# Opening of a cross-attention stage: own tokens picked on TensorE, constants loaded a stage earlier, some work reordered

### Which function is being tuned?

```python
x = _layernorm(x + attn_abc(x, ...))                      # stage one
x = _layernorm(x + xattn(x, ctx_2048, ...))               # stage two
x = _layernorm(x + ffn(x, ...))                           # stage three

def xattn(h, cond):                                       # 8 groups of 2 query heads, 128 wide, 1601 context rows
    ln_out = _ln(h, ln_w, ln_b)
    q, qx, k, v = (_fp8_linear_pertensor(ln_out, w, w_scale, in_scale) for each)
    kx, vx = split(cond @ w_kv_x.T)                       # f32
    q, k, qx, kx = (_ln(t) over the 128 of a head)
    core, xout = _gqa(q, k, v), _gqa(qx, kx, vx)          # softmax(q k / sqrt(d)) v
    catq = _div_clamp_fp8(concat(core, xout), proj_smooth)
    return catq @ wproj.T * (proj_in_scale * proj_w_scale)
```

### What was edited?

The seven small constants of stage two are loaded in stage one. TensorE multiplies the normalised rows with a diagonal choice (`select`, the identity times 0 or 1) instead of turning a third tile, and signals the own part by itself. Group 0's values are made and copied after the last two context projections of group 1, in another bank; ScalarE rounds group 1's own weights after them. VectorE takes the self maximum ahead of two context sums, the self sum ahead of the second row maximum, and picks the tokens of the residual in group 0. GpSimd scales group 1 later and splits its own part in two halves, one ahead of group 0's self normalisation and one behind it.

```diff
@@ stage one, sync
                 elif i == KD:
                     load_group(sp, wb, dram, 1)
+                    for n in CONSTS:
+                        sp.dma_start(wb[n][:], dram[n]).then_inc(wb["consts_in"], 16)
@@
+CONSTS = {"own_tile": [P, TT], "ln_w": [P, KD], "ln_b": [P, KD], "in_scales": [P, KD, len(QUANT)], "ln_params": [P, 8],
+          "smooth": [P, GROUPS, 4], "proj_scales": [P, 2]}
@@
+def low_own_half(pool, wb, g, kd):
+
+    heads, _ = PARTS["own"]
+    pool.wait_ge(wb["hi_own"], g + 1)
+    low = pool.tensor_tensor(wb["w"][1][:, kd, heads], wb["raw"][g % 2][:, kd, heads], wb["w"][0][:, kd, heads].bitcast(F32), ALU.subtract)
+    if kd == KD - 1:
+        low.then_inc(wb["split_own"], 1)
@@ order of the banks
-        small("X", 0, 3), small("V", 0), small("X", 1, 3)
+        small("X", 0, 3), small("X", 1, 3)
+        order.append((("V", 0), 3))
@@ stage two, sync
-            sp.dma_start(own[:], dram["own_tile"]).then_inc(s["own_in"], 16)
-            for n, dst in (("ln_w", lnw), ("ln_b", lnb), ("in_scales", inv), ("ln_params", ln), ("smooth", inv_smooth), ("proj_scales", pscale)):
-                sp.dma_start(dst[:], dram[n]).then_inc(s["consts_in"], 16)
@@ gpsimd
-            scale_group(pool, wb, 1)
             x_roots(0, 0)
             low_group(pool, wb, 1, "ctx")
             qk_roots(0)
             x_roots(0, 1)
+            scale_group(pool, wb, 1)
             x_roots(1, 0)
-            low_group(pool, wb, 1, "own")
+            low_own_half(pool, wb, 1, 0)
@@
                 last.then_inc(s["norm_self"], 1)
                 if g == 0:
+                    low_own_half(pool, wb, 1, 1)
                     x_roots(1, 1)
@@ scalar
-                sl.wait_full(act, "HT")
+                act.wait_ge(s["own_turned"], 1)
                 act.wait_ge(s["consts_ready"], 1)
                 for n, (src, y, first) in enumerate(((slice(T, NX), y_own, 0), (slice(0, T), y_all, 2))):
+                    if n:
+                        sl.wait_full(act, "HT")
+                    width = src.stop - src.start
                     for kd in range(KD):
-                        last = act.activation(hT[:, kd, src], flat(at("HT"))[:, kd * NX + src.start:kd * NX + src.stop], ACT.Identity, bias=lnb[:, kd:kd + 1], scale=lnw[:, kd:kd + 1])
+                        last = act.activation(hT[:, kd, src], flat(at("HT"))[:, 512 * n + kd * width:512 * n + (kd + 1) * width], ACT.Identity, bias=lnb[:, kd:kd + 1], scale=lnw[:, kd:kd + 1])
@@
             qk_turned(0)
+            x_drained(1, 2)
+            x_drained(1, 3)
             first_values_copied()
             high_group(act, wb, 1, "own")
-            x_drained(1, 2)
-            x_drained(1, 3)
@@ vector
+            def own_selection():
+
+                dve.wait_ge(wb["consts_in"], 16 * len(CONSTS))
+                for t in range(TT):
+                    last = dve.tensor_scalar(select[:, t], ident[:], own[:, t:t + 1], 1.0, ALU.mult, ALU.mult)
+                last.then_inc(s["own_ready"], 1)
@@
             x_stats(0, 0)
+            own_selection()
             layernorm_rows(dve, nm, LN_INNER, xn, x_res, mv, rstd)
-            dve.wait_ge(nm["normed"], rows_normed(LN_INNER))
-            dve.wait_ge(s["own_in"], 16)
-            own_tokens(0, xn, xn_part, xn[:, TT])
-            dve.wait_ge(s["consts_in"], 16 * 6)
@@
             qk_split(0)
-            own_tokens(1, x_res, picked, x_own[:, 0])
-            x_stats(1, 2)
-            x_stats(1, 3)
             for g in range(GROUPS):
                 f, more, project = g + 1, g + 1 < GROUPS, 0 < g < GROUPS - 1
                 self_max(g)
+                if g == 0:
+                    x_stats(1, 2)
+                    x_stats(1, 3)
                 row_max(g, 0, 0)
+                if g == 0:
+                    self_sum(g)
                 row_max(g, 0, 1)
                 row_max_joined(g, 0)
-                self_sum(g)
+                if g:
+                    self_sum(g)
                 row_max(g, 1, 0)
                 if g == 0:
                     x_normed(1, 0)
@@
                 if more:
                     row_sums(g)
+                if g == 0:
+                    own_tokens()
                 if more:
                     inputs_stats(f)
@@ tensor, rows_turned
                 pe.wait_ge(s["own_ready"], 1)
+                pe.wait_ge(nm["normed"], rows_normed(LN_INNER))
                 sl.wait_free(pe, "HT")
+                ps = flat(at("HT"))
                 for kd in range(KD):
-                    for t in range(TT + 1):
-                        m = pe.transpose(flat(at("HT"))[:, (kd * (TT + 1) + t) * P:(kd * (TT + 1) + t + 1) * P], xn[:, t, kd * P:(kd + 1) * P], ident[:])
+                    for t in range(TT):
+                        m = pe.matmul(ps[:, kd * P:(kd + 1) * P], xn[:, t, kd * P:(kd + 1) * P], select[:, t], start=t == 0, stop=t == TT - 1)
+                m.then_inc(s["own_turned"], 1)
+                for kd in range(KD):
+                    for t in range(TT):
+                        m = pe.transpose(ps[:, 512 + (kd * TT + t) * P:512 + (kd * TT + t + 1) * P], xn[:, t, kd * P:(kd + 1) * P], ident[:])
                 sl.filled(m, "HT")
@@
             qk_turned(0)
-            first_values()
             x_projected(1, 2)
             x_projected(1, 3)
+            first_values()
```

More of the change, by code:

```diff
@@ L753, in attention_two @@
         ident, neg_half, to_integer, from_integer = (const[n] for n in ("ident", "neg_half", "to_integer", "from_integer"))
-        ln, inv_smooth, pscale = sb("ln_params", [P, 8]), sb("inv_smooth", [P, GROUPS, 4]), sb("pscale", [P, 2])
-        lnw, lnb, inv, own = sb("lnw", [P, KD]), sb("lnb", [P, KD]), sb("inv_scales", [P, KD, 4]), sb("own_tile", [P, TT])
+        own, lnw, lnb, inv, ln, inv_smooth, pscale = (wb[n] for n in CONSTS)
         qk_stats, qk_mv, qk_rstd = sb("qk_stats", [P, 6, 6]), sb("qk_mv", [P, 6, 2]), sb("qk_rstd", [P, 6])
@@ L767, in attention_two @@
         start = flat(probs_x)
-        xn = start[:, 0:3 * D].rearrange("p (t d) -> p t d", t=TT + 1)
+        xn = start[:, 0:TT * D].rearrange("p (t d) -> p t d", t=TT)
         hT = start[:, 3 * D:6 * D].rearrange("p (k n) -> p k n", k=KD)
-        picked, xn_part = start[:, 6 * D:7 * D], start[:, 7 * D:8 * D]
+        select = start[:, 6 * D:7 * D].rearrange("p (t n) -> p t n", t=TT)
         y_all, e_all = (views(start[:, c0:c0 + 2 * D].bitcast(BF16)) for c0 in (8 * D, 10 * D))
@@ L773, in attention_two @@
         y_own, e_own = (views(ff_raw[:, c0:c0 + D].bitcast(BF16)) for c0 in (6 * D, 7 * D))
-        names = ("consts_in own_in wp_in wp_hi_done wp_split memsets consts_ready pad_set qk_copied qk_stat qk_eps "
+        names = ("wp_in wp_hi_done wp_split memsets consts_ready pad_set qk_copied qk_stat qk_eps "
                  "qk_rms qk_centred qk_normed qk_turned q_hi qk_lo x_squared x_copied x_summed x_eps x_rms x_normed kx_hi "
@@ L778, in attention_two @@
                  "rounded_s rounded_x rounded_v part_ready own_ready hT_ready y_ready rounded ff_in ff_abs ff_inv ff_wide "
-                 "ff_done had_in had_copied first_qk")
+                 "ff_done had_in had_copied first_qk own_turned")
         s = {n: sem("b_" + n) for n in names.split()}
@@ L1265, in output_added, with own_tokens @@
                                                     op0=ALU.mult, op1=ALU.add), "PJ", g)
[L1267 to L1271, removed]
+            def own_tokens():
+                dve.tensor_scalar(x_own[:, 0], x_res[:, 0], own[:, 0:1], 1.0, ALU.mult, ALU.mult).then_inc(s["part_ready"], 1)
+                dve.wait_ge(s["part_ready"], 1)
+                dve.scalar_tensor_tensor(out=x_own[:, 0], in0=x_res[:, 1], scalar=own[:, 1:2], in1=x_own[:, 0], op0=ALU.mult, op1=ALU.add).then_inc(s["own_ready"], 1)
+            def own_selection():
[3 more added lines that the diff above has]
+                last.then_inc(s["own_ready"], 1)
             def ternary_scale():
@@ L1354, in _ @@
                 if g:
+                    if g == 1:
+                        dve.wait_ge(s["own_ready"], 2)
                     output_added(g - 1)
@@ L1875, in program @@
                   "mean": sm("w_mean", [P, KD])}
-            wb.update({n: sem("w_" + n) for n in ("in0", "in1", "scaled", "mean_step", "centred", "hi_own", "hi_ctx", "split_own", "split_ctx")})
+            wb.update({n: sm("c_" + n, shape) for n, shape in CONSTS.items()})
+            wb.update({n: sem("w_" + n) for n in ("consts_in", "in0", "in1", "scaled", "mean_step", "centred", "hi_own", "hi_ctx", "split_own", "split_ctx")})
             attention_abc(nc, sem, x_res, c, wb, const, dram)
```

### What does the profiler show before the change?

One profiled execution on the slowest core, in us unless ns is written; L12 is line 12 of the kernel. 1 busy time (PEld: TensorE's weight loads), 2 busy tenths in 40 slices (PEclk: granted clock), 3 DMA queues, 4 the chain that ended last, 5 costly groups with the idle time before them and its releaser, 6 DMA issues. The chain is left out here.

```text
span 432.7 us, 6862 instructions; the slowest of 8 cores (429.1 to 432.7 us)
## 1 busy us (share of the span) xinstructions
PE 377.5 (87%) x2572; PEld 346.5 (80%) x2572; DVE 289.8 (67%) x586; ACT 251.5 (58%) x449; POOL 228.7 (53%) x225
## 2 busy tenths in 40 slices
PE   1998899998858787899999999999999999979392
PEld 1988788997857786789899899899899899968251
DVE  2175759767667887758768768669669665653554
ACT  3435364452413746777677687678868877684122
POOL 1444839462834425678738737737737733733030
PEclk9999999999868899999999999999999999999766
DMA  7740470801003122004106006001321301010000
GB/s 194 235 158 0 152 242 1 245 2 48 2 0 100 51 94 100 2 2 171 73 1 211 34 0 238 8 0 51 109 87 50 121 11 42 0 48 2 0 0 14
DMA packets 7376, 31.34 MB, mean 72 GB/s; under 512 B 2096, under 2 KB 2224, under 8 KB 5040
## 3 DMA queue, kind: packets, MB, share of 16 engines
q1 hardware_dynamic: 7344, 30.91, 21.3%
HBM read 30.77 MB, written 0.13 MB: 71 GB/s over the span
## 5 line engine op out<-in xcount | busy, mean ns | idle before, releaser
L139 PE MATMUL b_slot<-wb_hi,ctx_features_hi 128*128 128x256 f32 (+1 forms) x208 | 62.5, 301 | 1.1 <-PEq L156 1.1
L140 PE MATMUL b_slot<-wb_lo,ctx_features_hi 128*128 128x256 f32 (+1 forms) x208 | 59.1, 284 | 0.0
L141 PE MATMUL b_slot<-wb_hi,ctx_features_lo 128*128 128x256 f32 (+1 forms) x208 | 58.7, 282 | 0.0
L1516 PE MATMUL b_slot<-pT,vx 128*128 128x256 f32 (+1 forms) x208 | 50.0, 379 | 0.0
L727 POOL TENSOR_TENSOR wb_lo<-wb_raw,wb_hi 128x1536 fp32r<-128x1536 f32 (+1 forms) x16 | 39.3, 2464 | 19.0 <-ACT wb_hi L721 19.0
L1516 PEld LDWEIGHTS b_slot<-pT,vx 128*128 128x128 f32 (+1 forms) x208 | 38.1, 190 | 3.8
L1231 DVE TENSOR_REDUCE mxp<-b_slot 128x1 f32<-128x800 f32 (+1 forms) x32 | 31.0, 986 | 15.1 <-PE b_slot L141 14.9
L139 PEld LDWEIGHTS b_slot<-wb_hi,ctx_features_hi 128*128 128x128 f32 (+1 forms) x208 | 39.0, 188 | 1.6 <-issue 1.3
L1034 ACT ACTIVATE probs_cross<-b_slot,mxx 128x800 f32<-128x800 f32 (+1 forms) x32 | 29.4, 926 | 17.8 <-DVE mxx L1235 17.4
L140 PEld LDWEIGHTS b_slot<-wb_lo,ctx_features_hi 128*128 128x128 f32 (+1 forms) x208 | 38.9, 187 | 0.6
L141 PEld LDWEIGHTS b_slot<-wb_hi,ctx_features_lo 128*128 128x128 f32 (+1 forms) x208 | 39.0, 188 | 0.0
(11 more groups left out here) (306 smaller groups left out, 1182.2 us busy)
## 6 DMA issues: line engine op xcount, KB each, us to landing
wb_raw<-dram_w_group SPq DMA_DIRECT2D x8, 1024.0 KB, 9.3
vg_raw<-dram_abc_vg SPq DMA_DIRECT2D x4, 1024.0 KB, 8.0
wp_raw<-dram_w_proj SPq DMA_DIRECT2D x8, 512.0 KB, 4.3
sqk_raw<-dram_abc_sqk SPq DMA_DIRECT2D x3, 768.0 KB, 5.6
wo_raw<-dram_abc_wo SPq DMA_DIRECT2D x4, 512.0 KB, 4.9
ff_raw<-dram_w_gate SPq DMA_DIRECT2D x2, 1024.0 KB, 6.4
ff_raw<-dram_w_up SPq DMA_DIRECT2D x2, 1024.0 KB, 7.1
ff_raw<-dram_w_down SPq DMA_DIRECT2D x2, 1024.0 KB, 6.6
```

Of the source, the lines that this page charges most:

```text
L139: pe.matmul(out, lh, rh, start=first, stop=False, **kw)
L140: pe.matmul(out, lh, rl, start=False, stop=False, **kw)
L141: return pe.matmul(out, ll, rh, start=False, stop=last, **kw)
L1516: last = pe.matmul(at("OX", g)[:, 0, 0:2 * P], vx[g % 2][0:r, t], pT[m % 2][0:r, i], start=t == 0, stop=t == CT - 1)
```

### How long did it take before?

| | us |
|---|---|
| median of 3 runs | 434.8 (433.32 to 435.08) |
| the profiled execution's time | 434.38 |
| its span, slowest core | 432.7 |
| TensorE busy | 377.5 (87%) |
| VectorE busy | 289.8 (67%) |
| ScalarE busy | 251.5 (58%) |
| GpSimd busy | 228.7 (53%) |

### What happened to the run time?

Slower: a run takes 0.71% more time than it did.

The changed kernel takes 437.02 us (436.27 to 438.29, 6 runs) against 434.47 us before (433.32 to 435.08, 6 runs). The ratio is 1.0071, with a 95% interval of 1.0056 to 1.0087: slower by 0.7%. The forecast was 434.3 us with a range up to 436.2.

A forecast was written before the change was run, and what follows sets the result against it. TensorE was taken to bound stage two, with another chain, through GpSimd's root, starting group 1. Terms: -0.8 + 0.8 us, about nothing, perhaps about 0.5 us from removed waits; forecast 434.3 us, range 431.8 to 436.2.

The forecast's parts named there:

- the prediction of no change: Whole kernel: time stays within half a per cent, 434.3 us; chance 0.63, against faster 0.25 and slower 0.12.
- the picks in the chain at 0.8 us: Own tokens, 0.35 and 0.48 us on VectorE, stand ahead of group 1's statistics instead of in idle time: +0.8 us.
- the gain from picking the own rows on TensorE: Copies to `hT`: what follows comes about 0.25 us earlier, not by TensorE's whole wait, as ScalarE is still draining.
- the root 0.8 us earlier: GpSimd's root, awaited by the second `x_normed` in group 1's chain: some 0.8 us earlier, the 0.25 us included.
- an earlier self sum: Group 0's self sum, taken earlier on VectorE: about 2 us earlier, a gain for GpSimd's root.
- half a split on GpSimd: Between self normalisation and root, GpSimd now does half of the split: about 1.75 of 3.50 us.
- the two waits of 1.5 us ahead of the self scores and the self probabilities: TensorE's opening of stage two: earlier draining and an earlier sum should remove most of both 1.5 us waits.
- the forecast's way to slower: Small `ssq` scaling meets the split's first half, ahead of the row maxima: chain 1.3 us longer, 436.1 us; slower 0.12.

The follow-up runs named there:

- the kernel with both edits: The changed kernel with own tokens picked ahead of the groups again and GpSimd's root ahead of the split's second half; median 437.3 us, ratio 1.0061 to the kernel before.

### Why the prediction of no change was wrong

**The main cause.** The two VectorE instructions that pick the residual's own tokens, 0.35 and 0.48 us, were moved from a time in which VectorE was idle into the chain that starts group 1: last exponentials, cross sums, statistics (the batch-norm rows of group 1's queries and keys), turned queries, first scores. With this part alone put into the kernel before, the ratio of the times was 1.0048 (1.0021 to 1.0074); with it alone taken out of the change, the ratio fell from 1.0071 to 1.0023 (1.0000 to 1.0047). It works twice. Group 1's statistics start 0.77 us later in both pairs of profiles. And TensorE's wait for the low parts of the keys grows from 1.4 or 1.5 to 2.2 or 2.3 us; behind the longer wait its clock fell to 1.2 GHz on three of eight cores with the change and on six of eight with the part alone, behind the shorter one on none. On the cores that fell there, group 1's first scores came 10.8 to 10.9 us after its statistics instead of 10.1.

**What was right.** The forecast had the picks in the chain at 0.8 us, and that is what they cost there. It put the gain from picking the own rows on TensorE at about 0.25 us, since ScalarE was still draining; ScalarE now starts those copies without any idle time, where it had 0.25 us.

**The step that failed: the root 0.8 us earlier.** The forecast set an earlier self sum, about 2 us, against half a split on GpSimd, about 1.75 us, and counted 0.8 us in favour, with 0.25 us for the own rows; these terms make 0.5. GpSimd's self normalisation did start 1.6 us earlier (37.2 instead of 38.8 us into the stage, medians of eight cores, counted from the stage's first batch-norm row), but the half of the split behind it took 1.84 us. So the root started at 39.89 instead of 39.70 us, and the key normalisation that waits for it at 42.15 instead of 41.94. The 0.8 us earlier became 0.2 us later, and the gain that was to pay for the picks was not there. Taking the root ahead of that half gave back little: the key normalisation then started 2.0 us earlier, but it took 2.51 instead of 1.10 us beside the split, and the statistics came 0.53 us earlier.

Nor did the two waits of 1.5 us ahead of the self scores and the self probabilities mostly go, as forecast: they became 0.6 and 1.4 us, since TensorE came to the second as much earlier as the probabilities did. Part of the earlier self sum was lost as the forecast's way to slower had it: the small scaling of `ssq` took 0.87 us, until GpSimd's half of the split was done, and the row maxima and the self sum stood behind it. The scaling of 128x5 ended at 166.68 us and the split at 166.66. The Trainium skill, "SBUF — State Buffer", section "SBUF: two separate sides", says that GpSimd and VectorE, the latter in a two-port mode or with two inputs in SBUF, share a pair of ports as an exclusive lock, held for a whole instruction. The trace agrees as to the waiting, and does not show in which mode the scaling ran.

**What the forecast left out: the clock.** It counted waits of TensorE by their length and took those off the chain as free. In the profile before, no core's clock falls from 34 to 66 us of the stage; with the change five of eight cores have a fall there. Products of probabilities and values that took 1.89 us then took 3.39. On the three cores that fell behind the longer wait 0.8 us of this came through to group 1's first scores; on the two that fell some 12 us earlier, behind the wait for the self probabilities, nothing did. The Trainium skill, "TensorE: Matmul & The Clock Gate", section "What's actually happening", says that the clock has two levels and follows how busy the engine has been; the trace agrees, with 1.00 and 0.50 and short mixtures. With products that nobody reads put into three of the waits, no core fell, and the ratio was 1.0039 (1.0021 to 1.0056). But these products themselves held every core up by 0.7 us between the statistics and the first scores, so that this is no price of the clock.

**Why the whole is more than the chain.** The time is that of the slowest of eight cores. On the median core group 1's first scores came 1.0 us later (58.08 against 57.06), of which 0.77 us are the picks and 0.2 us the later root; a core that fell behind the longer wait loses another 0.8 us. The delay lasts: on the median core the first scores of the last group came 0.95 us later. That does not close the sum, as the medians of the times differ by 2.5 us, and the two slowest cores of the profiled execution, 434.1 and 433.6 us, had group 1's first scores at 58.1 and 58.0 us, so not late by a fall. From the last group's first scores to the end the cores took 54.8 to 56.6 us before and 55.2 to 57.0 us with the change. In that part TensorE's clock falls on every core of both kernels, for a loss of 9.0 to 13.9 us of full-speed time (1 less the granted clock, summed over the stretch), and the three cores that lost over 13 us took 56.6 to 57.0 us.

With the picks put back and the root taken ahead of the second half of the split, the cores that kept their clock started group 1 at 56.5 to 56.7 us, earlier than before, and the kernel still took 437.3 us. Its median core was 0.5 us over the one before, its slowest 2.7. That fits the four cores that fell in its profile, which is of its slowest run; that the falls are the whole reason is not shown.

**What stays open.** The 0.2% that is left with the picks put back, whose interval touches no change; the price of the clock by itself, as the filled waits were filled too long; why the kernel with filled waits was faster than the change, though group 1 started no earlier; and what the change does to the falls at the end of stage two and in stage three.

### What carries over to other kernels?

Before moving work out of one engine's way, look up which chain runs through the place it goes to: 0.83 us of work in idle VectorE time became 0.77 us of the path. An earlier start is only worth what is left after everything put between it and the next waiter. And where several cores must finish, look at TensorE's waits with what its clock does behind them, core by core and to the end of the kernel, since the slowest core sets the time.

### What did the runs show that was not expected?

Nearly equal waits end differently on cores that run the same program: of eight cores, six fell behind a wait of 2.3 us and two did not, in two profiles of the kernel with the picks alone moved. One fall lost about 1.7 us of TensorE's full-speed time (1 less the granted clock, summed over its 1 us stretches) but delayed group 1's first scores by about 0.8 us behind the longer wait, and not at all behind the wait for the self probabilities. In the kernel with both edits four cores lost 3.4 to 5.1 us in this way from 39 to 54 us of the stage, beside waits of 1.4 and 0.7 to 1.4 us in a row and without one of 2.2.
